# Divided steps with an own order per engine, expert weights split per tile, column weights and masks left in PSUM

**Profile.** How to read it: one execution, slowest core, us unless ns; L and a number is a source line. 1 busy time by engine, 2 the same in 40 slices (tenths; PEclk the granted TensorE clock), 3 DMA queues, 4 the chain that set the end, 5 groups by cost and what they waited for, 6 DMA issues and landing times. The chain is left out here.

```text
span 1370.3 us, 10821 instructions
## 1 busy us (share of the span) xinstructions
PE 749.1 (55%) x3080; PEld 556.4 (41%) x3080; DVE 603.9 (44%) x1158; ACT 331.9 (24%) x605; POOL 518.1 (38%) x379
## 2 busy tenths in 40 slices
PE   4355274274274493846644188887555544636731
PEld 3243163153153272634433166665444433524420
DVE  2245337347347556475667333443333333432221
ACT  1322222222223232223321133332121111112210
POOL 0045246246246446566567300111223333112246
PEclk9999999999999999999555589998555555556555
DMA  7234233233234212322322055553000000034421
GB/s 287 67 89 121 67 91 89 67 91 89 67 86 128 65 47 67 78 50 62 73 54 50 13 156 156 161 161 97 8 8 9 11 11 9 5 77 108 108 61 35
DMA packets 83895, 105.44 MB, mean 77 GB/s; under 512 B 46524, under 2 KB 58760, under 8 KB 83836
## 3 DMA queue, kind: packets, MB, share of 16 engines
q1 hardware_dynamic: 77742, 96.37, 26.1%
q0 software_dynamic: 5856, 7.81, 2.0%
q10 hardware_dynamic: 238, 0.57, 0.1%
HBM read 44.63 MB, written 22.32 MB: 49 GB/s over the span
## 5 line engine op out<-in xcount | busy, mean ns | idle before, releaser
L1310 POOL TENSOR_TENSOR sb_acc<-sb_acc,sb_prod 128x1024 f32<-128x1024 f32 x128 | 307.3, 2417 | 366.6 <-DVE sb_prod L1044 366.5
L504 PE MATMUL ps_t<-sb_vbd,sb_hx 128*128 128x256 f32 x576 | 171.6, 454 | 179.8 <-DVE sb_prod L1044 148.0
L504 PEld LDWEIGHTS ps_t<-sb_vbd,sb_hx 128*128 128x128 f32 x576 | 134.7, 321 | 216.9 <-DVE sb_prod L1044 161.5
L1044 DVE TENSOR_TENSOR sb_prod<-ps_t,sb_hy 128x1024 f32<-128x1024 f32 x128 | 153.5, 1218 | 43.8 <-PE ps_t L504 35.5
L1322 POOL DMA_INDIRECT xs<-sb_xr,sb_idx x64 | 81.7, 1276 | 105.1 <-DVE sb_idx L1121 89.3
L1168 DVE TENSOR_TENSOR sb_stage<-ps_t,sb_stage 114x512 f32<-114x512 f32 x69 | 47.7, 692 | 71.5 <-ACT sb_stage L865 61.4
L1328 POOL DMA_DIRECT2D ys<-sb_prod x23 | 16.5, 716 | 157.7 <-DVE sb_prod L1175 157.7
L983 DVE SCALAR_TENSOR_TENSOR sb_stage_w<-sb_stage_h,sb_wide,sb_stage 128x684 fp32r<-128x684 f32 (+1 forms) x20 | 27.4, 1372 | 101.3 <-ACT sb_stage_h L761 101.3
L1345 POOL DMA_INDIRECT sb_prod<-ys,sb_jdx x64 | 61.3, 958 | 23.0 <-issue 20.9
L1030 DVE TENSOR_TENSOR sb_hats<-sb_hat,sb_hats 128x768 fp32r<-128x768 f32 x24 | 36.6, 1526 | 66.2 <-ACT sb_hats L814 66.2
L490 PE MATMUL ps_c<-sb_dwT,sb_omx 68*128 68x256 f32 x144 | 65.0, 623 | 0.0
(11 more groups left out here) (241 smaller groups left out, 1529.3 us busy)
## 6 DMA issues: line engine op xcount, KB each, us to landing
sb_hx<-sb_hats SPq DMA_DIRECT2D x384, 96.0 KB, 2.1
sb_hats<-wsp SPq DMA_DIRECT2D x23, 684.0 KB, 4.1
xs<-sb_x3t SPq DMA_DIRECT2D x16, 512.0 KB, 6.5
wsp<-sb_stage_w SPq DMA_DIRECT2D x16, 342.0 KB, 3.4
sb_acc<-in_w2T SPq DMA_DIRECT2D x23, 192.0 KB, 4.1
sb_prod<-xs SPq DMA_DIRECT2D x64, 64.0 KB, 2.0
sb_stage_w<-usp SPq DMA_DIRECT2D x32, 128.0 KB, 2.1
ys<-sb_prod POOLq DMA_DIRECT2D x55, 64.0 KB, 2.5
```

The lines of the kernel that those rows point to most:

```text
L504: last = mm(tb[u % 2][:, j * 256:(j + 1) * 256], hx[q % 3][:, j, o:o + P], vbd[n % 2][:, j * 256:(j + 1) * 256], start=True, stop=True)
L1044: v.tensor_tensor(o.rearrange("p (g c q) -> p g c q", g=G, q=H), tb[u % 2][:, :].rearrange("p (g c q) -> p g c q", g=G, q=H), w, ALU.mult) ...
L1310: g.tensor_tensor(acc[n % 2][:, t, :], acc[n % 2][:, t, :], prod[a % 3][:, :], ALU.add).then_inc(s_pool_acc, 1)
```

**Timings so far.**

| what | before |
|---|---|
| device time of three runs | 1379.85, 1374.93, 1372.38 us, median 1374.93 |
| the profiled execution | 1372.1 us, span 1370.3 us |
| PE busy | 749.1 us (55%), 3080 instructions |
| DVE busy | 603.9 us (44%), 1158 |
| POOL busy | 518.1 us (38%), 379 |
| ACT busy | 331.9 us (24%), 605 |
| convolution, first tap to last add | 57.7 to 761.1 us |
| first experts, first tile to last store | 787.3 to 955.4 us |
| attention | 955.4 to 1199.3 us |
| second experts | 1199.3 to 1323.6 us |
| final | to 1370.3 us |

**Computes.**

```python
x = x + deform_conv(_ln_c(x))                      # per image
t = _to_tokens(x)
t = t + moe(_ln_t(t), 8 experts, hidden 682, top 2)    # first experts
x = _from_tokens(t, x)
x = x + linear_attention(_ln_c(x), 8 heads of 32)  # per image
t = _to_tokens(x)
t = t + moe(_ln_t(t), 16 experts, hidden 128, top 2)   # second experts
```

**Change tried.**

1. The common list is gone. `streams()` gives each kind of work as a list of its own (convolution `a`, taps `t`, after the taps `p`, scatters `s`, zeroing `z`, tile loads and splits `x`, `u` and `d` for the experts' two products, even and odd images of the attention `e` and `o`), and a written string per engine, `WEAVE`, says from which stream that engine takes its next step. `walk()` follows it.
2. Steps are divided where the engine changes: `depthwise` into three, `values` into four groups of matmuls (placed behind `depthwise` and `offsets`), `rows` into distances and weights, statistics and normalising, `qkv` into three, `rank` into rank, picks and slots.
3. The pieces, `wsp`, `usp` and the staging buffers are gone. An expert's weights lie in one row of `wcat` (or `ucat`), the part to be split stored twice; SP loads them per tile, ACT rounds, DVE takes the rest on partitions 64 to 127. Three load buffers in place of two.
4. `columns`: Abs and Relu work in place in PSUM, ACT's rounding and DVE's subtraction read PSUM. Offsets and masks are read from PSUM `pa` by DVE; ACT's copy is gone.
5. The gates are computed once for all images of an expert stage (`gate_tops`, `gates`), no longer in each image's `top`.
6. `hits`, `picks` and the attention's bias addition move from DVE to POOL; the tile stores from POOL to SP. Eight of the 16 zeroing writes of `xs` go out later. Four `xr` buffers instead of two, and buffers of their own for what shared space.

The diff, cut to its core:

```diff
+WEAVE = {
...
+    "pool": """
+        ttaatttttt tttttttttt atttttpttp tptstatttt tttttttttp tttptpttat ttttttttst tttptttptp ttattttttt tstttttptt ttaptptttt
...
+        """,
+}
+def streams():
+    conv, taps, post = [], [], []
     for n in range(B):
+        conv += [("x_tokens", n), ("stats", n, 0), ("norm", n, 0), ("xn_channels", n), ("cv1", n), *(("depthwise_row", n, i) for i in range(3)),
...
+        post += [("sampled", n), ("z", n), ("x1", n), ("stats", n, 1), ("norm", n, 1)] + routing(n, 0)[:-1]
...
+def routing(n, m):
+    return [("xf", n, m), ("logits", n, m), ("top", n, m), ("hits", n, m), ("rank", n, m), ("picks", n, m), ("slots", n, m), ("scatter", n, m)]
+def walk(engine, steps):
+    left = {s: iter([x for x in stream if x[0] in steps]) for s, stream in streams().items()}
+    for s in "".join(WEAVE[engine].split()):
+        name, *args = next(left[s])
+        steps[name](*args)
@@ SP
+            def load(j):
...
+                sp.dma_start(raw[b], A["wcat"][:, bass.ds(e * WB, WB)]).then_inc(s_ldw[b], 16)
+            def mout(j):
+                sp.wait_ge(s_dve_yt, j + 1)
+                sp.dma_start(ys[j * TILE:(j + 1) * TILE, :].rearrange("(t p) c -> p t c", p=P), yt[j % 2][:, :, 0:C]).then_inc(s_sty[j % 2], 16)
@@ PE
+            def value_rows(n, i):
...
+                if i == 0 and n:
+                    pe.wait_ge(s_act_hh, 9 * n)
+                    pe.wait_ge(s_dve_hl, NTRI * n)
             def columns(n, r):
...
-                pe.wait_ge(s_act_c, 4 * n + 1 + r)
+                if r == 0:
+                    pe.wait_ge(s_act_c, n + 1)
+                else:
+                    pe.wait_ge(s_act_hh, 3 * q)
+                    pe.wait_ge(s_dve_hl, q)
@@ ACT, columns
-                af(hat[b][:, :], cb[:, 0:TRI * PIX], ACT.Abs).then_inc(s_act_c, 1)
-                act.wait_ge(s_act_c, 4 * n + 2 + r)
-                af(hat[b][:, :], hat[b][:, :], ACT.Relu, scale=-1.0, bias=1.0).then_inc(s_act_hh, 1)
+                af(cb[:, 0:TRI * PIX], cb[:, 0:TRI * PIX], ACT.Abs).then_inc(s_act_hh, 1)
+                act.wait_ge(s_act_hh, 3 * q + 1)
+                af(cb[:, 0:TRI * PIX], cb[:, 0:TRI * PIX], ACT.Relu, scale=-1.0, bias=1.0).then_inc(s_act_hh, 1)
...
+                af(hath[b][:, :], cb[:, 0:TRI * PIX], ACT.Copy).then_inc(s_act_hh, 1)
+            def split(j):
...
+                af(w13[b], raw[j % LB][:, 0:2 * W0], ACT.Copy).then_inc(s_act_w, 1)
@@ DVE, columns, rows and splits
-                v.tensor_tensor(hatl[b][:, :], hat[b][:, :], hath[b][:, :], ALU.subtract).then_inc(s_dve_hl, 1)
+                v.tensor_tensor(hatl[b][:, :], cb[:, 0:TRI * PIX], hath[b][:, :], ALU.subtract).then_inc(s_dve_hl, 1)
...
+                v.tensor_tensor(w, w, V(pa[:, o:], [[1, K * G], [0, H]]), ALU.mult).then_inc(s_dve_hy, 2)
...
+                v.tensor_tensor(w13[b][C:P, :], raw[j % LB][C:P, 0:2 * W0], w13[b][C:P, :], ALU.subtract).then_inc(s_dve_w, 1)
@@ POOL
+            def hits(n, m):
...
+                g.tensor_tensor(hit[m][:, :, :], o[:, :, 0, :], o[:, :, 1, :], ALU.add).then_inc(s_pool_hit[m], 1)
+            def picks(n, m):
...
+                g.tensor_tensor(pick[m][:, :, :, :], oh[m][:, TT * n:TT * n + TT, :, :], V(rank[m][:, :, :], [[e, TT], [0, 2], [1, e]]),
+                                ALU.mult).then_inc(s_pool_pk[m], 1)
```

More of the change, by code:

```diff
@@ L31 @@
 RING = 4
+LB = 3
 W0 = CPE0 * CH0
[L33 to L41, removed]
-    for n in range(B):
[L43 to L50, removed]
@@ L53, in moe0_order @@
-def moe0_order():
-    out = [(-1, ("route", 0))]
-    for j in range(J0):
[L56 to L63, removed]
-    for n in range(B):
[L65 to L69, removed]
@@ L74, in moe1_order @@
     for i in range(J1 // 2):
[L75 to L80, removed]
+        tiles += [("nsplit", i), ("nx", i)] + ([("nload", i + LB)] if i + LB < J1 // 2 else [])
+        ups += [("nup", i)]
+        downs += [("ndown", i), ("nout", i)]
+    tiles += [("gate_tops", 1), ("gates", 1)]
     for n in range(B):
-        out += spread([("gather", n, 1), ("x4", n), ("store", n)], 0.5 * n, 0.5 * n + 1)
-    return [s for _, s in sorted(out, key=lambda x: x[0])]
+        att[n % 2] += [("gather", n, 1), ("x4", n), ("store", n)]
@@ new lines, in streams @@
+    zeros = [("zeros", g) for g in range(E1)]
+    scatters = [("scatter", n, 0) for n in range(B)]
+    return {"z": zeros, "s": scatters, "t": taps, "a": conv, "p": post, "d": downs, "u": ups, "x": tiles, "e": att[0], "o": att[1]}
+def routing(n, m):
[5 more added lines that the diff above has]
+        steps[name](*args)
+    assert not any(list(x) for x in left.values())
@@ L310, in build, with loads @@
         n_const = 16 * len(consts)
-        order = conv_order(len(pieces)) + moe0_order() + attention_order() + moe1_order() + final_order()
+        def loads(b):
+            return (J0 + LB - 1 - b) // LB
         block = ctx.enter_context(nc.Block())
@@ L401, in route @@
[L401 to L417 removed]
+                        sp.dma_start(nt[b][:, a, :, d, :], rows).then_inc(s_ldx[b], 16)
@@ L425, in store @@
                 sp.dma_start(out[n], outT[n % 2][:, :]).then_inc(s_out[n % 2], 16)
-            steps = {"piece": piece, "columns": columns, "x1": x1, "route": route, "mout": mout, "nout": nout, "store": store}
-            for name, *args in order:
-                if name in steps:
-                    steps[name](*args)
+            steps = {"zeros": zeros, "columns": columns, "x1": x1, "route": route, "load": load, "mout": mout, "nload": nload, "nout": nout, "store": store}
+            walk("sp", steps)
             for b in range(2):
@@ L737, in _ @@
             mm(pb[0:C, 0:C], op_[:, :], cv2[:, :], start=True, stop=True).then_inc(s_pe_comb, 1)
-            for name, *args in order:
-                if name in steps:
-                    steps[name](*args)
+            walk("pe", steps)
         @block.scalar
@@ L1094, in step, with gates @@
+            def gates(m):
+                done = [2]
                 def step(ins):
```

607 lines of the change are left out of this document (302 added, 305 removed).

**Predicted.** The prediction took strict order, all five queues walking one list, to bound the kernel. From 1372.1 us it summed -260 (convolution), +4 (chain), -17 (first experts), -60 (attention) and 0 (second experts, end) to 1039, forecast 1040, range 960 to 1160.

**Outcome.** Faster: a run takes 17.8% less time than it did.

The changed kernel takes **1131.8 us**, median of four runs (1130.96 to 1133.46), where the kernel before takes 1377.3 (four runs, one more than in the table ahead): a ratio of 0.822, 95% interval 0.819 to 0.825. The forecast was 1040, with a range of 960 to 1160.

A forecast was written before the change was run, and what follows sets the result against it.

The forecast's parts named there:

- Strict order as the bound: Whole kernel: all five queues walk one list, so the engine that arrives early waits; no engine full except in first experts.
- The pieces at -90: Convolution: about 90 of the 260 us gain from weight pieces gone, four images of about 103 becoming 81.
- Convolution, -260 forecast: Convolution stage: ends at 501 us where it was 761, at 58 us an image, bounds 50 and 81.
- 6 x 58: Convolution: images 1 to 6 at 58 us each, 348 us, taken for a walked period of 53.5.
- Chain behind the last add: After the convolution: square root behind two scatters +3, first weight split +2 to +4, gates -2; together +4 us.
- First experts: First expert stage: PE stays the bound and most of its 24.3 us idle returns; -17 us, bounds 0 and -24.
- Attention: Attention: a pair's images become two streams, 22 us an image for 30.2; -60 us, bounds -112 and 0.
- Second experts: Second expert stage: SP's transfer count and 7.1 us stay the same; 0, between -10 and +15 for bunched loads and stores.
- Clock: Rival, convolution: PE's clock rises, POOL becomes the bound at 50 us an image, 990 us in all; chance 0.17.
- Head-of-line waits: Rival: written order misfits lock-dependent durations, each miss stops three engines; period 72, 1134 us; chance 0.22.
- Slower by the column bank: Rival, convolution: PE's column or value matmuls wait for DVE's subtraction behind taps; 1384 us; chance 0.04.
- one SBUF input is free: DVE beside POOL: two SBUF inputs and a POOL instruction block each other, one does not; hats subtraction taken at 0.96.

The follow-up runs named there:

- e2: Changed kernel with one common order for all engines, divided parts put back side by side: 1349 us, ratio to the kernel before 0.979.
- e1: Kernel before with 6 of its 20 weight pieces left, first experts' tiles all using expert 0's weights: 1317 us in one run.
- e3: Changed kernel with Abs and Relu of the columns into an SBUF tile again and the column bank released after Abs: 1138.3 us.
- e7: Changed kernel with 3 of the 9 depthwise products of an image on PE, the other 6 left out: 1092.1 us, single run.
- e4: Changed kernel with the rows' split ahead of the weights' split on ACT and DVE in both expert stages: 1123.3 us.
- e9: On top of e4, even rhythm in the second experts in place of bunches of four, row product one step ahead: 1111.7 us, ratio to before 0.808.
- e12: Changed kernel with two of the four matmuls of every tap done twice, same result: 1099.6 us, one run.
- e5: Changed kernel with another order on PE alone, taps spread evenly between the prepared steps of images 2 to 6: 1153.1 us.
- e8: On top of e4, even rhythm in the second experts in place of bunches of four, row product two steps ahead: 1165.8 us.
- e6: Changed kernel with POOL's adds over 512 of the 1024 columns, half of the sum left out: 1083.3 us, single run.

**Why the prediction was right or wrong.**

**Strict order as the bound: right, shown by e2.** The own orders, with the divided parts apart, give 109 us of the convolution, all 38 of attention, and hide 76 us in the expert stages.

**The pieces at -90: a little high.** e1 shows 46 us with 14 pieces gone, 72 by estimate for all 20. The prediction counted four images at 103; there were three (103 to 107) and one at 86.6. And the step "four images of 103 that would be 81" had no price on the other side: under the common order the expert stages take 85 us more, with the weights loaded raw and split per tile and the stores on SP.

**Convolution, -260 forecast, -216 measured, the step that failed.** By its parts: first tap at 61.4 and not 57.7 (+4, of which the early release of e3 gives back 2: the bank wait above, costed at nothing); image 0 54.0 for 50 (+4); images 1 to 6 381 us for 348 (+33); image 7 48.9 for 45 (+4). The busy times behind it, means over images 1 to 6 (115.4 to 496.7), were near: PE 50.2 us for 49.4, DVE 42.4 for 40.7, POOL 42.6 for 47.8 (the window 549.00:629.28 held a slow scatter, see below). DVE's 42.4 is the sum that the prediction names for hats that stay locked, but not for that reason: the hats came out at 0.946 as forecast, and the normalising of `xr` has 2.8 us an image more that nobody had in the sum (last section).

What failed is the step from one walked image to all: "6 x 58". The mean period is 63.6. I took 58 for a walk that gave 53.5, and that image (377.8 to 435.7) does take 57.9, but by luck: its time holds 43.6 us of PE work and not the 49.4 that the walk went by, and POOL bounds it. The written strings differ from image to image, and the images in whose time PE prepares more take 82.6 and 67.3. PE sets them (e7), at 84% of its time. The prediction's own sign of being wrong, first taps over 70 us apart, is there for one image of six; POOL is busy 69% of the stage for "over 75%", PE 77% for "over 80%".

**Chain behind the last add: right.** +4 forecast, +6 measured. POOL's square root stands behind the two scatters as foreseen, 10 us after the last add where the earlier trace rows have 7.4:

```profile
555.63 0.21 POOL L1365 TENSOR_TENSOR sb_rs<-sb_mv,sb_epst 128x2 f32<-128x2 f32 x1
```

**First experts, -17 forecast, -3 measured.** The splits take 1.34 us on ACT and 1.58 on DVE (1.50 and 1.63 forecast). The 3 us are not from the order: PE's busy time falls from 143.1 to 135.7 with the same products (granted clock 0.94, then 0.99), and its idle time grows from 24.6 to 29.0. What failed is that "most of PE's idle time comes back": the wait for a transfer became a wait for the row bank (16.4 us, above), behind DVE's weight split; with rows first it moves on to the `down` products (e4). The group of the kernel before that had the wait for a transfer:

```profile
L571 PE MATMUL ps_t<-sb_hx,sb_hats 128*114 128x256 f32 x138 | 44.2, 340 | 12.2 <-DMA sb_acc<-in_w2T 11.7
```

So tiles are 7.2 us apart for 6.5. That the chain through ACT and DVE is the bound, with PE busy 135.7 of 164.7, is what these waits suggest; no run shortened a split.

**Attention, -60 forecast, -38 measured.** The period was nearly right, the ends were not. Row products of two images that start a pair:

```profile
808.77 2.07 PE L618 MATMUL ps_t<-sb_flat,sb_prod 64*128 64x256 f32 x4 [0.47 <-ACT sb_prod L881]
...
855.39 2.07 PE L618 MATMUL ps_t<-sb_flat,sb_prod 64*128 64x256 f32 x4 [0.47 <-ACT sb_prod L881]
```

46.6 us for two images, 23.3 each for 22. But 217 is 31 more than 8 x 23.3, where before the change 255.6 was 14 more than 8 x 30.2. Filling and draining the two streams costs 17 us more than before; I took 5.

**Second experts, 0 forecast, +12 measured,** in the range of -10 to +15, and for the most part by the cause that stood beside its upper end: bunches (e9).

**The rivals.** *Clock:* the order alone did not raise it; a denser PE does (e12). *Head-of-line waits:* its kind of wait is there, but its time came right by luck. It put 84 of its 94 us over the forecast into the period, at 72 us an image. Measured are 63.6, and the whole convolution is 44 us over the forecast; the other 49 are attention 22, first experts 14, second experts 12 and the chain 2, less 1 at the end. *Slower by the column bank:* excluded; PE waits 10 us in all for the subtraction, all of it ahead of the first tap. POOL's waits at the picks are 1.6 us each, 9.5 up to 496 us, and cost no more than forecast.

**What to carry to other kernels.**

Give each engine its own order only together with the others': of four hand changes here two gained 8 and 12 us (e4, e9) and two cost 21 and 42 (e5, e8). A list on one engine is right only against what the others want next, and a step that reads a loaded buffer belongs at least a transfer's time behind the step that frees the buffer. Write every image's time alike, or price each: the mean period, not that of the image you walked, is what the stage takes. Work that is moved out of a crowded stage is not gone: price it in the stage that takes it, under the order that it will have there. And where PE decides with its clock at 1.2 GHz, try making it busier: in the one run here that did, it paid.

**What the runs showed of the hardware that was not expected.**

The block between DVE and POOL goes both ways, and reading PSUM lifts it for both. In the kernel before, the row distances (two SBUF inputs) take 1.90 us on average and in the changed kernel, from PSUM, 1.35. So do the row weights, which the prediction left locked though they too now read PSUM: 1.91, then 1.34. POOL's scatter beside them, kernel before:

```profile
226.70 2.10 POOL L1322 DMA_INDIRECT xs<-sb_xr,sb_idx  x1 [0.18 <-POOL sb_acc L1310]
229.10 0.96 POOL L1322 DMA_INDIRECT xs<-sb_xr,sb_idx  x1 [0.30 <-issue]
```

The first of these overlaps a 2.62 us row distance on DVE (225.12 to 227.74), the second no operation of DVE. In the changed kernel a scatter takes 0.987 us on average, before 1.276, which is 18 us of POOL that the prediction did not have. What still has two SBUF inputs and now meets an add got slower: the one-hot comparison of 32 columns takes 1.324 us on average, where it took 0.454 before (0.19 in seven of eight places).

```profile
L1096 DVE TENSOR_TENSOR sb_oh<-sb_wide,sb_ix 128x32 f32<-128x32 f32 x8 | 10.6, 1324 | 0.3
```

The costliest case has only one tile in SBUF as input: DVE's normalising of `xr`, 64 columns with two scalars a partition. The kernel before, then the changed kernel, then there the same operation with its input in PSUM:

```profile
L997 DVE TENSOR_SCALAR sb_xr<-sb_x1t,sb_mv,sb_rs 128x64 f32<-128x64 f32 x16 | 4.3, 311 | 15.8 <-POOL sb_rs L1362 15.8
...
L1016 DVE TENSOR_SCALAR sb_xr<-sb_x1t,sb_mv,sb_rs 128x64 f32<-128x64 f32 x16 | 27.1, 1735 | 5.0 <-POOL sb_rs L1367 5.0
...
L1016 DVE TENSOR_SCALAR sb_xn<-ps_pa,sb_mv,sb_rs 128x64 f32<-128x64 f32 x16 | 4.7, 334 | 1.2 <-POOL sb_rs L1367 1.2
```

In the old order POOL computed the square root and then waited, so the normalising ran alone. In the new one POOL goes on to two adds, and the two normalising operations last as long as these, with PE behind them:

```profile
215.21 4.63 POOL L1328 TENSOR_TENSOR sb_acc<-sb_acc,sb_prod 128x1024 f32<-128x1024 f32 x2
215.44 4.46 DVE L1016 TENSOR_SCALAR sb_xr<-sb_x1t,sb_mv,sb_rs 128x64 f32<-128x64 f32 x2
219.95 0.64 PE L441 MATMUL ps_pb<-sb_wide,sb_xr 128*64 128x128 f32 x2 [3.77 <-DVE sb_xr L1016]
```

So the prediction's short form, one SBUF input is free, does not hold for this operation. With POOL's adds at half length (e6) its mean is 0.693. It is 23 us of DVE and up to 18 us of PE's waiting that the prediction did not have; how much of the time hangs on it no run shows, since none gave it a PSUM input or another place.
